# Two box-filter similarity layers on eight cores: spare matmuls at two stage starts, raw sums and a transpose moved, a copy moved ahead, float32 t for two more blocks, an early join four blocks later

## The chip, the cores and the metric

The kernel runs on the 8 cores of one Trainium2 chip, each with its own slice of the data; no core waits for another. The metric is the device time of the slowest core in microseconds.

## The reference

`x` is (2, 256, 256, 384) float32. Two layers of the same form follow each other:

```python
WINDOW = (1, 5, 20); FILL = 1.0
# per layer: v = _gn(x), then x = x + conv(v)
def _gn(v, G=32, eps=1e-5):      # mean and variance over H, W and the 12 channels of a group
    ...
    return ((g - m) / jnp.sqrt(s + eps)).reshape(v.shape)
def conv(x):
    s = box_sum(box_sum(x, 1, w0), 2, w1)                       # width 5 along W
    num = box_sum(s * s, 3, w2)                                 # width 20 along C
    d = box_sum(box_sum(box_sum(x * x, 1, w0), 2, w1), 3, w2)
    ...                                                         # norm counts the pixels of the window
    return jnp.nan_to_num(num / (d * norm[None, :, :, None]), nan=FILL)
```

## The kernel before

Each core holds one image and a slab of 132 channels, transposed so that the pixels of a row lie on the 128 partitions. The 256 rows are 16 tiles of 16 rows (2.1 MB each), of which 7 fit in SBUF. A tile is a *visit* of four *blocks* of four rows: blocks 0 to 63 are layer 0, blocks 64 to 127 layer 1.

**A block.** TensorE (PE) does four groups of matmuls: `squares_summed` (band over W on the centred and squared rows, into `t_ps`, L707), `rows_summed` (band on the raw rows, into `s_ps`, L745), `den_summed` (window over C on t, into `den_ps`, L778) and `num_summed` (window over C on the squared s, into `num_ps`, L798). A float32 matmul stands in the trace as two instructions. ScalarE (ACT) takes t out of PSUM (`take_t`, L516), takes s (`take_s`, L524), makes the squares and computes 1/den as an exponential of a logarithm (L580, L586). VectorE (DVE) adds extra terms (`whole_den`, L967), refines the reciprocal (`approach` L924, `refine` L933), multiplies (`weigh`, L942) and measures the rows of the next layer's mean and variance (`bn_stats`, L839) between. GpSimd (POOL) centres rows (L377), cuts float32 values in bfloat16 thirds (L390, L398, L418) and adds the ratio to the tile (`add_ratio`, L408).

For most blocks t is cut into three bfloat16 parts: `top` by ACT, `mid` by DVE (`cut_mid`, L985), `low` by POOL (`cut_low`), and den is 24 bfloat16 matmuls. For the blocks in `PLAIN` ACT writes t as float32 and den is 8 float32 matmuls, with no cuts; there `squares_summed` of the next block waits for `t_taken` instead of `mid_cut`.

**Start of a layer.** DVE aggregates the statistics of every lane (`bn_aggr`, L871). A matmul with 1/128 everywhere spreads the mean over all partitions (L660), DVE forms `lane_dev` (three small operations, L875 to L877) and copies the mean into `mean_row` (L879), and a second such matmul gives the variance (L660 again). ACT takes its logarithm and exponential; DVE refines and copies `rstd_row`; PE transposes it (L680); DVE makes `rvar_col` from it, by which `take_t` scales. POOL waits for `mean_row` and then centres blocks 0, 1 and 2; ACT squares them, behind the logarithm in its queue. In layer 0 the two channels that the 128 partitions do not hold have sums of their own: `raw_extra_sums(0)` and `(1)` (L643) and `extra_sums` (L687), each of them matmuls with 512 columns, and `extra_terms` on DVE (L907 on); den of block 0 waits for these.

**Early statistics.** To shorten `bn_aggr`, the first `EARLY[layer]` tiles are joined ahead: `sum_early` (L846, L847), `take_gaps` (L854) and `join_early` (L863 to L865). In layer 1's case they stand behind blocks `JOIN_AT`, `JOIN_AT + 2` and `JOIN_AT + 4` of layer 0; in the load they stand behind tile `EARLY[0]` and the two next. Two of their operations have both inputs in SBUF: L854 and L865.

**Spare matmuls.** At the turn PE does `WARM_UP[0]` matmuls of 512 columns whose result nobody reads, between the last matmuls of layer 0 and the mean of layer 1 (L650), and `WARM_UP[1]` behind the transpose of the mean (L671).

The order on each engine is written out by hand; an engine works its queue in order, and semaphores tie the engines together.

## Time and profile before

| | us |
|---|---|
| three runs | 966.67, 967.87, 967.88 (median 967.87) |
| profiled execution, device time | 966.59 |
| its span, slowest core (core 6) | 964.6 |
| spans of the other cores | 962.7 to 963.8 |
| busy in the span | PE 834.7, DVE 835.7, ACT 733.3, POOL 719.0 |

The span runs from the first to the last instruction of the slowest core; the rest of the device time lies around it. The load of the input fills the first 110 us, layer 0 ends and layer 1 begins near 558 us. PE and DVE are both busy for 87% of the span.

### The profile page before, as it was taken

To read this page: it belongs to the slowest core of one execution; us is meant where nothing else is said; L and a number is where in the kernel's file an instruction comes from. 1 tells how busy PE (TensorE), PEld (TensorE's weight loads), DVE (VectorE), ACT (ScalarE), POOL (GpSimd) and SP (SyncE) were. 2 spreads that over 40 slices of the span, in tenths; PEclk is the share of its full clock that TensorE was granted. 3 is DMA by queue.
4 is the path that set the end of the run, shared out by engine and by line. 5 is a ranking of instruction groups with operands and counts; after the bars stand their busy time and mean duration, and the time that the engine had idled before them with its cause. 6 is when DMAs were issued, how large, how long until landed. Compare 5 with 4: busy or idle time off the path is not lost.

```text
span 964.6 us, 24118 instructions; the slowest of 8 cores (962.7 to 964.6 us)
## 1 busy us (share of the span) xinstructions
PE 834.7 (87%) x9962; PEld 820.6 (85%) x9962; DVE 835.7 (87%) x1145; ACT 733.3 (76%) x1262; POOL 719.0 (75%) x387
## 2 busy tenths in 40 slices
PE   0000399999999999999999989999999999999997
PEld 0000289999999999999999779999999999999997
DVE  4788867999999999999999958888888888888887
ACT  0000189888889888888877469999999999999984
POOL 0000158999999999999988557888888888888884
PEclk9999999999999999999999989999999999999998
DMA  9999502244455555200000002444444444222223
GB/s 276 342 338 339 170 2 91 55 161 170 159 181 181 182 181 181 91 2 2 2 2 2 1 1 92 181 181 181 182 181 170 182 169 183 80 92 81 92 81 147
DMA packets 9900, 129.84 MB, mean 135 GB/s; under 512 B 1216, under 2 KB 1472, under 8 KB 2240
## 3 DMA queue, kind: packets, MB, share of 16 engines
q1 hardware_dynamic: 9792, 128.31, 37.5%
q8 instruction: 79, 1.29, 0.5%
q14 instruction: 29, 0.24, 0.1%
HBM read 74.24 MB, written 54.07 MB: 133 GB/s over the span
## 4 chain that ended last, share of the span: by engine, by line
PE 76%; DVE 10%; DMA 9%; ACT 3%; issue 1%; POOL 0%; DVEq 0%; ACTq 0%
PE t_ps L707 22%; PE num_ps L798 21%; PE s_ps L745 17%; PE den_ps L778 14%; DMA tile<-x_dram 9%; DVE stats L839 4%; DVE den_ps L924 1%; DVE shared L933 1%; DVE shared L942 1%; ACT shared L580 1%; DVE mid L985 1%; ACT shared L586 1%; ACT square L505 1%; PE num_ps L643 1%; DVE lane_mv L871 0%
## 5 line engine op out<-in xcount | busy, mean ns | idle before, releaser
L418 POOL TENSOR_TENSOR low<-mid 128x1024 bf16<-128x1024 f32 (+3 forms) x128 | 239.2, 1869 | 68.5 <-DVE mid L985 68.5
L798 PE MATMUL num_ps<-band_c,sT 128*128 128x120 f32 (+1 forms) x2048 | 254.1, 277 | 3.4 <-DVE tile L958 1.7
L707 PE MATMUL t_ps<-band_w,square 128*128 128x130 f32 (+1 forms) x2048 | 251.8, 276 | 1.6 <-DVE mid L985 0.7
L798 PEld LDWEIGHTS num_ps<-band_c,sT 128*128 128x128 f32 (+1 forms) x2048 | 239.8, 193 | 3.7 <-issue 3.7
L707 PEld LDWEIGHTS t_ps<-band_w,square 128*128 128x128 f32 (+1 forms) x2048 | 238.8, 188 | 3.3 <-DVE mid L985 1.4
L516 ACT ACTIVATE top<-t_ps,rvar_col 128x512 bf16<-128x512 f32 (+1 forms) x252 | 170.2, 688 | 41.8 <-PE t_ps L707 27.9
L839 DVE BATCH_NORM_STATS2 stats<-tile 128x6 f32<-128x384 f32 (+2 forms) x367 | 167.4, 513 | 28.1 <-DMA tile<-x_dram 27.3
L924 DVE SCALAR_TENSOR_TENSOR den_ps<-den_ps,shared 128x960 f32<-128x960 f32 (+1 forms) x126 | 140.6, 1116 | 54.4 <-ACT shared L586 54.4
L408 POOL TENSOR_TENSOR tile<-tile,shared 128x960 f32<-128x960 f32 (+1 forms) x65 | 143.0, 2201 | 43.4 <-DVE shared L942 43.4
L745 PE MATMUL s_ps<-band_w,tile 128*128 128x130 f32 (+1 forms) x608 | 78.0, 282 | 111.4 <-DMA band_c<-bands_c_dram 111.1
L505 ACT ACTIVATE square<-tile,mean_row 128x384 f32<-128x384 f32 (+1 forms) x315 | 169.4, 603 | 0.0
L580 ACT ACTIVATE shared<-den_ps 128x480 f32<-128x480 f32 (+1 forms) x252 | 130.6, 551 | 50.6 <-DVE den_ps L967 50.5
L745 PEld LDWEIGHTS s_ps<-band_w,tile 128*128 128x128 f32 (+1 forms) x608 | 72.4, 194 | 111.6 <-DMA band_c<-bands_c_dram 111.1
L985 DVE SCALAR_TENSOR_TENSOR mid<-t_ps,rvar_col,top 128x1024 f32<-128x1024 f32 (+3 forms) x128 | 161.4, 1262 | 4.9 <-ACT top L516 4.5
L390 POOL TENSOR_TENSOR rows_mid<-tile 128x960 f32<-128x960 f32 (+1 forms) x90 | 164.3, 1825 | 0.0
L398 POOL TENSOR_TENSOR rows_low<-rows_mid 128x960 bf16<-128x960 f32 (+1 forms) x90 | 164.3, 1825 | 0.0
L778 PE MATMUL den_ps<-band_b,top 128*128 128x120 bf16 (+1 forms) x1000 | 158.1, 214 | 3.3 <-DVE shared L933 2.8
L778 PE MATMUL den_ps<-band_b,low 128*128 128x120 bf16 (+1 forms) x1000 | 157.9, 213 | 0.0
L778 PE MATMUL den_ps<-band_b,mid 128*128 128x120 bf16 (+1 forms) x1000 | 157.8, 213 | 0.0
L524 ACT ACTIVATE sT<-s_ps,less_col,rstd_col 128x1024 f32<-128x1024 f32 (+1 forms) x128 | 153.0, 1195 | 0.0
L933 DVE SCALAR_TENSOR_TENSOR shared<-den_ps,shared 128x960 f32<-128x960 f32 (+1 forms) x126 | 139.5, 1107 | 4.3
L586 ACT ACTIVATE shared<-shared 128x480 f32<-128x480 f32 (+1 forms) x252 | 132.7, 581 | 0.0
(95 smaller groups left out, 1233.4 us busy)
## 6 DMA issues: line engine op xcount, KB each, us to landing
tile<-x_dram SPq DMA_DIRECT2D x24, 2112.0 KB, 27.9
out_dram<-tile SPq DMA_DIRECT2D x15, 2112.0 KB, 7.2
first_layer_out<-tile SPq DMA_DIRECT2D x9, 2112.0 KB, 15.7
tile<-first_layer_out SPq DMA_DIRECT2D x9, 2112.0 KB, 9.5
tile<-x_dram SPq DMA_DIRECT2D x2, 1056.0 KB, 37.2
out_dram<-tile SPq DMA_DIRECT2D x3, 528.0 KB, 2.6
out_dram<-tile SPq DMA_DIRECT2D x2, 264.0 KB, 2.1
band_w<-bands_w_dram SPq DMA_DIRECT2D x1, 512.0 KB, 37.4
```

The source lines that it names most:

```text
L390: nc.gpsimd.tensor_tensor(rows_mid[k % 2][:, :, 0:n], rows, top_half_rows(rows), ALU.subtract).then_inc(rows_mid_cut, 1)
L398: nc.gpsimd.tensor_tensor(rows_low[k % 2][:, :, 0:n], mid_rows, top_half_rows(mid_rows), ALU.subtract).then_inc(rows_low_cut, 1)
L418: nc.gpsimd.tensor_tensor(low[q % 2][0:n, bank], mid[q % 2][0:n, bank], top_half(mid[q % 2][0:n, :])[:, bank], ALU.subtract).then_inc(low_ ...
L505: nc.scalar.activation(square[visit % 2][:, :, c], rows[:, :, c], ACT.Square, scale=-1.0, bias=mean_row[:, CG * k:CG * k + 1]).then_inc(ti ...
L516: nc.scalar.activation(into[q % 2][0:n, bank], t_ps[0:n, bank], ACT.Copy, scale=rvar_col[0:n, :]).then_inc(t_taken, 1)
L524: nc.scalar.activation(sT[q % 2][0:n, :], s_ps[0:n, :], ACT.Square, bias=less_col[0:n, :], scale=rstd_col[0:n, :]).then_inc(s_taken, 1)
L707: last = nc.tensor.matmul(t_ps[0:n, into:into + WN], square[visit % 2][:, e * BSEG + (2 * b + r) * HALVES + j, 0:n], band_w[:, 1, j, at:at ...
L745: last = nc.tensor.matmul(s_ps[0:height, into:into + WN], part, band, start=(r == 0 and j == 0 and i == 0), stop=(r == 1 and j == HALVES - ...
L778: last = nc.tensor.matmul(sums[:, b * BANK + s * m:b * BANK + (s + 1) * m], part, band[0:n, at:at + m], start=(s == 0 and i == 0), stop=(s ...
L798: last = nc.tensor.matmul(num_ps[:, b * BANK + s * m:b * BANK + (s + 1) * m], sT[q % 2][0:n, pixels], band_c[0:n, at:at + m], start=(s == ...
L839: last = nc.vector.bn_stats(stats[:, k, column * 6:(column + 1) * 6], tile[:, :, CG * k:CG * (k + 1)])
L985: nc.vector.scalar_tensor_tensor(mid[q % 2][0:n, bank], t_ps[0:n, bank], rvar_col[0:n, :], top[q % 2][0:n, bank], ALU.mult, ALU.subtract). ...
```

## The change

Six edits: (1) `WARM_UP` gets a first entry of 7: so many spare matmuls at the very start of PE's queue, when tile 14 has landed; the entry for the turn goes from 6 to 9. (2) `raw_extra_sums(0)` stands ahead of the mean's matmul, `raw_extra_sums(1)` takes its old place, and nothing is left between the squares and `extra_sums`. (3) `turn_deviations`, the transpose of `rstd_row`, stands between the two banks of the first block's squares instead of ahead of both. (4) The copy of `mean_row` stands ahead of the three `lane_dev` operations. (5) `PLAIN` takes in blocks 61 and 62. (6) `EARLY` goes from 11 and 12 tiles to 12 and 13, and `JOIN_AT` from 52 to 56.

```diff
-PLAIN = [63, 64]
-JOIN_AT = 52
+PLAIN = [61, 62, 63, 64]
+JOIN_AT = 56
-EARLY = [11, 12]
-WARM_UP = [6, 1]
+EARLY = [12, 13]
+WARM_UP = [7, 9, 1]
...
             def _(pe):
+                pe.wait_ge(constants_set, 1)
+                pe.wait_ge(*arrived(WHOLE - 1))
+                for _ in range(WARM_UP[0]):
+                    nc.tensor.matmul(t_ps[:, 0:BANK], over_p[:], tiles[(WHOLE - 1) % SLOTS][:, 0:4, 0:P],
+                                     start=True, stop=True)
                 pe.wait_ge(consts_landed, 64)
-                pe.wait_ge(constants_set, 1)
...
                     rows_summed(layer * NBLOCK)
-                    if layer == 1:
+                    if layer == 0:
+                        raw_extra_sums(0)
+                    else:
                         pe.wait_ge(refined, after(NBLOCK - 2))
-                        warm_up(WARM_UP[0])
+                        warm_up(WARM_UP[1])
...
                     turn_means(layer)
                     if layer == 0:
-                        raw_extra_sums(0)
+                        raw_extra_sums(1)
...
                     finish_sums(layer)
+                    squares_summed(start, range(1))
                     turn_deviations(layer)
-                    squares_summed(start)
+                    squares_summed(start, range(1, 2))
                     if layer == 0:
-                        raw_extra_sums(1)
                         extra_sums()
...
                     dve.wait_ge(sums_given, 3 * layer + 1)
+                    nc.vector.tensor_copy(mean_row[:].rearrange("p (k c) -> p k c", c=CG),
+                                          mean_ps.unsqueeze(2).to_broadcast([P, GROUPS, CG])).then_inc(mean_ready, 1)
                     link(nc.vector.tensor_tensor(lane_dev[:, 0, :], mean_l, mean_ps, ALU.subtract))
                     link(nc.vector.tensor_tensor(lane_dev[:, 0, :], lane_dev[:, 0, :], lane_dev[:, 0, :], ALU.mult))
                     nc.vector.tensor_tensor(lane_dev[:, 1, :], lane_dev[:, 0, :], var_l, ALU.add
                                             ).then_inc(sums_asked, 1)
-                    nc.vector.tensor_copy(mean_row[:].rearrange("p (k c) -> p k c", c=CG),
-                                          mean_ps.unsqueeze(2).to_broadcast([P, GROUPS, CG])).then_inc(mean_ready, 1)
```

PE's queue from its first instruction in the program. A row is a line of the kernel, the operation, what it writes and reads, its size and how many follow each other. Before:

```order
1 L745 MATMUL s_ps<-band_w,tile 128x130 x8
2 L660 MATMUL den_ps<-lane_mv,over_p 128x11
3 L660 MATMUL den_ps<-lane_dev,over_p 128x11
4 L676 MATMUL den_ps<-identity,mean_row 128x128
5 L643 MATMUL num_ps<-shared,band_w 128x512 x2
6 L680 MATMUL den_ps<-identity,rstd_row 128x128
7 L707 MATMUL t_ps<-band_w,square 128x130 x8
8 L643 MATMUL num_ps<-shared,band_w 128x512 x2
```

The same place now (the lines stand six lower in the file behind the new code):

```order
1 L639 MATMUL t_ps<-tile,over_p 128x512 x7
2 L751 MATMUL s_ps<-band_w,tile 128x130 x8
3 L647 MATMUL num_ps<-shared,band_w 128x512 x2
4 L666 MATMUL den_ps<-lane_mv,over_p 128x11
5 L666 MATMUL den_ps<-lane_dev,over_p 128x11
6 L682 MATMUL den_ps<-identity,mean_row 128x128
7 L647 MATMUL num_ps<-shared,band_w 128x512 x2
8 L713 MATMUL t_ps<-band_w,square 128x130 x4
```

Seven spare matmuls stand first, the first raw sums moved ahead of the mean (row 4), the second ones ahead of the squares, and the squares are cut in two banks around the transpose of `rstd_row`.

DVE's queue at the end of block 60 and the start of block 61, the last visit of layer 0. Before:

```order
504 L942 SCALAR_TENSOR_TENSOR shared<-num_ps,shared 128x960
505 L839 BN_STATS stats<-tile 128x6 x3
506 L967 TENSOR_TENSOR den_ps<-den_ps,extra_addden 128x2x4x2
507 L985 SCALAR_TENSOR_TENSOR mid<-t_ps,rvar_col,top 128x1024
508 L839 BN_STATS stats<-tile 128x6 x2
```

And now:

```order
500 L948 SCALAR_TENSOR_TENSOR shared<-num_ps,shared 128x960
501 L845 BN_STATS stats<-tile 128x6 x3
502 L869 TENSOR_REDUCE outer_sum<-lane_gap 128x11
503 L870 MEMSET stats 128x11
504 L871 SCALAR_TENSOR_TENSOR stats<-outer_sum,inner_sum 128x11
505 L973 TENSOR_TENSOR den_ps<-den_ps,extra_addden 128x2x4x2
506 L845 BN_STATS stats<-tile 128x6 x2
```

The join came in between the measuring of block 60 and `whole_den` of block 61, and the cut of block 62's t is gone. 

POOL's queue around `add_ratio` of block 60 (the 128x8x120 row). Before:

```order
190 L418 TENSOR_TENSOR low<-mid 128x1024
191 L390 TENSOR_TENSOR rows_mid<-tile 128x1024
192 L408 TENSOR_TENSOR tile<-tile,shared 128x8x120
193 L418 TENSOR_TENSOR low<-mid 128x1024
194 L398 TENSOR_TENSOR rows_low<-rows_mid 128x1024
```

And now:

```order
190 L390 TENSOR_TENSOR rows_mid<-tile 128x1024
191 L408 TENSOR_TENSOR tile<-tile,shared 128x8x120
192 L398 TENSOR_TENSOR rows_low<-rows_mid 128x1024
```

The cuts of t of blocks 61 and 62 are gone, so the low cut of block 63's rows follows the add directly.

## Rows read from the trace of the kernel before

**Rows 1.** The page's first line.

```profile
span 964.6 us, 24118 instructions; the slowest of 8 cores (962.7 to 964.6 us)
```

**Rows 2.** Timeline, end of the load: start us, us, engine, line, operation [idle before].

```profile
101.05 0.39 DVE L863 TENSOR_REDUCE outer_sum<-lane_gap 128x11 f32<-128x242 f32 x1
101.50 0.16 DVE L865 SCALAR_TENSOR_TENSOR stats<-outer_sum,inner_sum 128x11 f32<-128x11 f32 x1
...
102.19 10.87 DVE L839 BATCH_NORM_STATS2 stats<-tile 128x6 f32<-128x384 f32 x33 [0.53 <-DMA tile<-x_dram]
...
111.15 3.83 PE L745 MATMUL s_ps<-band_w,tile 128*128 128x130 f32 x16 [111.15 <-DMA band_c<-bands_c_dram]
113.09 2.23 DVE L871 BATCH_NORM_AGGREGATE lane_mv<-stats 128x2 f32<-128x39 f32 x11
```

**Rows 3.** Timeline, start of layer 0, same columns.

```profile
115.37 0.60 PE L660 MATMUL den_ps<-lane_mv,over_p 128*128 128x11 f32 x2 [0.39 <-DVE lane_mv L871]
...
116.50 0.28 DVE L879 COPY mean_row<-den_ps 128x132 f32<-128x132 f32 x1
...
116.63 0.60 PE L660 MATMUL den_ps<-lane_dev,over_p 128*128 128x11 f32 x2 [0.67 <-DVE lane_dev L877]
116.86 4.82 POOL L377 TENSOR_TENSOR square<-tile,mean_row 128x512 f32<-128x512 f32 x3 [116.42 <-DVE mean_row L879]
...
117.33 3.49 PE L643 MATMUL num_ps<-shared,band_w 128*128 128x512 f32 x4
...
118.33 0.62 ACT L489 ACTIVATE square<-square 128x512 f32<-128x512 f32 x1
...
120.77 1.95 PE L707 MATMUL t_ps<-band_w,square 128*128 128x130 f32 x16
...
121.92 1.52 ACT L516 ACTIVATE top<-t_ps,rvar_col 128x512 bf16<-128x512 f32 x2 [1.84 <-PE t_ps L707]
...
122.56 1.88 PE L643 MATMUL num_ps<-shared,band_w 128*128 128x512 f32 x4
...
127.91 0.75 DVE L907 TENSOR_SCALAR extra_addden<-den_ps,rvar_one 128x512 f32<-128x512 f32 x1 [3.68 <-PE den_ps L687]
...
131.85 1.03 ACT L580 ACTIVATE shared<-den_ps 128x480 f32<-128x480 f32 x2 [1.47 <-DVE den_ps L967]
```

**Rows 4.** Chain, den of blocks 50, 52 and 58: start us, us, what.

```profile
455.90 1.26 PE den_ps L778 x24
...
468.83 1.27 PE den_ps L778 x24
...
511.17 1.43 PE den_ps L778 x24
```

**Rows 5.** Timeline, VectorE and GpSimd, gaps and join.

```profile
489.80 2.25 DVE L854 TENSOR_TENSOR lane_gap<-stats,lane_mean 128x264 f32<-128x264 f32 x1
...
504.20 2.22 POOL L408 TENSOR_TENSOR tile<-tile,shared 128x960 f32<-128x960 f32 x1 [0.33 <-DVE shared L942]
...
504.97 1.49 DVE L865 SCALAR_TENSOR_TENSOR stats<-outer_sum,inner_sum 128x11 f32<-128x11 f32 x1
```

**Rows 6.** Timeline, VectorE, approach of block 60 and refinement of block 61.

```profile
527.86 1.17 DVE L924 SCALAR_TENSOR_TENSOR den_ps<-den_ps,shared 128x960 f32<-128x960 f32 x1 [0.89 <-ACT shared L586]
...
536.25 1.16 DVE L933 SCALAR_TENSOR_TENSOR shared<-den_ps,shared 128x960 f32<-128x960 f32 x1
```

**Rows 7.** Timeline at the turn, and one window with the granted clock (PEclk).

```profile
549.20 5.31 PE L650 MATMUL den_ps<-band_w 128*128 128x512 f32 x12
...
557.97 0.60 PE L660 MATMUL den_ps<-lane_mv,over_p 128*128 128x11 f32 x2 [3.46 <-DVE lane_mv L871]
...
559.47 6.71 POOL L377 TENSOR_TENSOR square<-tile,mean_row 128x480 f32<-128x480 f32 x4 [5.35 <-DVE mean_row L879]
...
561.85 3.14 PE L707 MATMUL t_ps<-band_w,square 128*120 128x130 f32 x16
...
core 6: us, PE busy (x) PEld busy (x) DVE busy (x) ACT busy (x) POOL busy (x), PEclk, DMA share, GB/s
558.00:562.00 4.00, 3.33 (x9) 2.04 (x10) 1.54 (x8) 1.26 (x4) 2.53 (x3) 0.50 0.00 0
```

More of the change, by code:

```diff
@@ L662, in finish_sums @@
                     if layer == 0:
-                        raw_extra_sums(0)
+                        raw_extra_sums(1)
                     else:
                         pe.wait_ge(refined, after(NBLOCK - 1))
-                        warm_up_near(WARM_UP[1])
+                        warm_up_near(WARM_UP[2])
                 def warm_up_near(times):
@@ L689, in extra_sums, with squares_summed @@
                         last.then_inc(extra_summed, 1)
-                def squares_summed(q):
+                def squares_summed(q, banks=range(2)):
                     n = IN[q // NBLOCK]
@@ L700, in squares_summed @@
                         pe.wait_ge(refined, after(NBLOCK - 1))
-                    for b in range(2):
+                    for b in banks:
                         wait_squared(pe, q, b)
```

## The prediction

> **What bounds the kernel now.** I read the page first: a span of 964.6 us [rows 1]. The profiled execution took 966.59 us, so about 2 us lie around the span. It is close to the lowest of the three runs (966.67) and 1.3 under their median (967.87). Then I read the chain of waits around the three places that the change touches, and the timelines there. In the long stretches TensorE (PE) sets the pace: blocks 50 and 52 of the first layer begin their den 12.93 us apart, 6.46 per block, and nothing stands between its matmuls [rows 4]. Nothing in those stretches is changed. The change lives where PE waits: the end of the load, the last twelve blocks of layer 0, and the turn to layer 1. All times below are of the slowest core. M is the end of the matmul that spreads the mean: 115.97 in layer 0 [rows 3] and 558.57 at the turn [rows 7].
>
> **End of the load.** VectorE (DVE) measures without a pause from 102.19 to 113.06 and then aggregates until 115.32 [rows 2]: that is the chain. The early join is now one tile later. Before, it ran in a gap in front of that stretch (from 101.05 to 101.66, 0.6 us); now it falls inside it, where DVE has no gap: +0.58. The eleven aggregations read 33 instead of 39 values. Nothing shows that slope; it lies between 0 and 6/39 of 2.23 = 0.34, and the slope between an operation of 11 elements (0.16) and one of 242 (0.39), 1.0 ns per element [rows 2], gives -0.07. The mean's matmul took 0.60 at a cold clock; PE is warm now, and I take 0.2 off. Sum: **+0.3**.
>
> The seven spare matmuls begin when tile 14 lands, at 102.1, and DVE's own measuring begins then too. Their size is that of the raw sums. At the cold price of 3.49/2 = 1.7 per matmul they would last to 114.0, at the warm price of 1.88/2 = 0.94 [rows 3] to 108.7. PE may start its rows at 111.15 [rows 2] at the earliest. I take the clock to rise part-way: rows, 1.9 us warm, then two raw matmuls, 1.8, end near 115.1, and the mean is asked for at 115.8. So they hide under DVE. Cold to their end, they would make M 1.9 late.
>
> **Start of layer 0.** Before: PE did two raw matmuls cold (3.49), then the transposes and all squares, then two raw ones warm (1.88) and the extra sums, and DVE's extra terms began at 127.91 = M+11.9 [rows 3]. Two of those matmuls go ahead of M, under DVE; the other two run warm in place of the cold ones. That alone is worth 1.7 on the way to the extra sums, and the clock some 1.6 more.
>
> Against it stands the copy of mean_row, now ahead of the three lane_dev operations. POOL starts centring 0.08 after the copy's end [rows 3], so at M+0.39 instead of M+0.89. The second lane_dev operation (squaring, two inputs in SBUF) can start at about M+0.43: 0.03 for the semaphore, 0.2 each for the copy and the first operation (before, the three operations put the copy's start at M+0.53 [rows 3]). What happens to such a DVE operation while POOL works is shown at the early join: an 11-element operation with both inputs in SBUF took 1.49 us at 504.97, while POOL's add ran from 504.20 to 506.42; it ended 0.04 behind POOL [rows 5]. The same operation with POOL idle took 0.16 [rows 2]. The 264-element subtraction took 2.25 [rows 5]. Operations with one operand in PSUM do not show it: the approach of block 60, of 960 elements, took 1.17 [rows 6].
>
> POOL's three centring instructions take 4.82 without a gap [rows 3], so about 1.2, 1.2 and 2.4. If DVE gets in between them, the squaring ends at M+1.65, the addition with var waits for the second instruction and ends at M+2.9, and the matmul of the variance, at M+0.66 before, starts at M+2.95. Behind it in PE's queue stand transpose, raw sums and all squares; behind its logarithm in ACT's queue stand the squares of block 0 (before, the first was ready at 118.95, 1.7 behind the end of the variance's matmul at 117.23 [rows 3]). Step by step: matmul to 3.35, raw sums to 5.25, bank 0 of the squares to 6.2, transpose 6.45, column ready 6.85, first take of t at M+6.9 (before 121.92 = M+5.95), bank 1 to 7.4, extra sums (3.45: from 124.44 to 127.9 [rows 3]) to M+10.85 against 11.9. ACT starts 0.95 later but had 1.47 idle ahead of its first logarithm of den at 131.85 [rows 3], plus short waits; the two meet. Worth **-1.1**. Between bounds: no hold -3.2; held only by the first instruction -2.2.
>
> **Weighing a rule.** On the row, the DVE operation that came second waited for the whole POOL instruction. The Trainium skill, SBUF — State Buffer, section "SBUF: two separate sides", says that whichever of the two starts first holds the shared ports for its whole instruction and that this concerns a DVE operation with two SBUF inputs. By that rule the copy placed first speaks against this change, and the hold falls on the second and third lane_dev operations and not on the first, which reads PSUM. Taken to the letter, the order of the starts decides between the forecast and rival A, 966.0 or 963.7.
>
> **Blocks 52 to 62.** Sums, gaps and join lie on DVE, which keeps up with PE but has little to spare. Before, they made PE's den of block 58 start at 511.17 instead of 468.83 + 6 x 6.46 = 507.6 [rows 4]: 3.5 lost. Moved four blocks later, PE runs free until den of block 56 (468.83 + 25.86 = 494.69). Then the same chain of 511.17 - 468.83 = 42.34 ends with the refinement of block 61, at 537.0. Block 60 measures two groups more than block 56 did, but POOL's add of the block starts with them, so they only shorten its hold on the join: no difference. Before, that refinement ended at 537.41 [rows 6]. Worth **-0.4**, not 3.5, since the last visit is DVE's anyway.
>
> Plain blocks 61 and 62: DVE loses two cuts and POOL two. But in block 60 DVE already sat idle 0.89 behind that cut, waiting for ACT's logarithm and exponential [rows 6]; in block 61 cut and measuring end with ACT's work. Gain 0. PE pays float32: 16 instructions near 1.9 against 24 in 1.27 [rows 3, 4], +0.6 in each of two blocks. It is covered by DVE's weighing (of the kind that takes 1.2) and two or three measured groups between one refinement and the next block's den; without that cover it is 1.2.
>
> **Turn.** Six spare matmuls ended at 554.5, and the clock fell: granted 0.50 from 558 to 562, and the squares took 3.14 instead of 1.95 [rows 3, 7]. Nine last 5.31 x 9/6 = 8.0, to 557.2, under the aggregation; the mean's matmul started at 557.97 [rows 7]. That warms it (-0.2), and the aggregation saves 0.06. Then the same hold: POOL's first two are about 1.15 long here (6.71 for one, one, two and two halves); the variance's matmul starts at M+2.8, the spare one ends at 4.4, bank 0 at 5.3, the transpose at 5.5, bank 1 at 6.5, against 564.99 = M+6.4 before [rows 7]. Net **-0.1**. Without a hold -1.9, with one instruction's hold -1.0.
>
> **Sum.** +0.3 - 1.1 - 0.4 - 0.1 = -1.3. Against the profiled 966.59 that is 965.3, against the median 966.6; since its runs stand in two spots, I say **966.0**.
>
> **Rivals.**
> A. *One hold instead of two.* The squaring slips in before POOL takes the ports (0.04 us decide). Then the variance is 1.2 earlier in both layers: layer 0 -2.2 + 0.3, turn -1.3, blocks -0.4: -3.6, 963.7.
> B. *No hold.* Against it stands the 11-element row. -3.2 + 0.3 - 0.4 - 1.9 = -5.2, 962.1.
> C. *Held twice and cold again.* With PE idle from M+0 to M+2.9 the clock can fall, as it did at the turn after 3.5 idle. Raw sums and bank 0 at half speed cost up to 2.5 in layer 0 and 2.1 at the turn: up to 970.6, about half of it likely, 968.
> D. *Slower: DVE does not get between POOL's instructions.* In the rows of before POOL had nothing to do behind the instruction that held DVE. Now it has: 4.82 us in layer 0 (variance +2.7), 6.71 at the turn (four instructions [rows 7], +4.7), and after the add of block 60 the low cut of rows stands ready, since the cut of block 62 between them is gone (+1.9). Together +9.3: 975. It decides once it holds at the turn alone.
> E. *Spare matmuls overrun* in the cold: +1.9 at the start, 967.9.
>
> **How the numbers follow.** Forecast 0.40, A 0.27, B 0.08, C 0.12, D 0.10, E 0.03. The measurement cannot tell less than 0.2%, 1.9 us, from no change. Faster by more: A, B and a little of the forecast, 0.41. Slower by more: D, most of C, 0.19. Within: 0.40. The range from 963.2 to 969.8 leaves out B and D; the forecast's own is 965 to 967.5, from the spread of cores (1.9) and runs (1.2).
>
> **What the profile after would show.** PE's first row at tile 14, its rows_sum near 1.9 instead of 3.83, M near 116.3. The second and third lane_dev operations far over 0.17 us, each ending with a POOL centring; if each stays at 0.17, B. The variance's matmul 2.9 behind M. Extra terms at M+10.8. Den of block 58 at once behind its rows, no wait of 1.4; the join at block 60 near 0.5 long and ending with POOL's add. After the turn, squares near 2 us and a granted clock of 1.0. I am wrong if the hold is absent or is never released between POOL's instructions, or if the join after the load meets a gap in DVE.

## The result, and the profile after

| | before | after |
|---|---|---|
| median of 7 runs each, us | 966.67 (965.96 to 967.88) | 969.90 (969.11 to 970.72) |
| ratio to before, 95% interval | 1 | 1.0031 (1.0019 to 1.0042) |
| span, slowest core | 964.6 | 968.0 |
| lowest and highest span of the others | 962.7, 963.8 | 965.0, 967.3 |

The changed kernel is 3 us slower, and the interval of the ratio lies above 1; I had forecast 1.9 us less than the median of the first three runs of before, with 969.8 as the upper end of the range. The page's first line and its line of busy times:

```profile
span 968.0 us, 24122 instructions; the slowest of 8 cores (965.0 to 968.0 us)
...
PE 844.3 (87%) x9966; PEld 824.3 (85%) x9966; DVE 835.7 (86%) x1143; ACT 732.1 (76%) x1262; POOL 714.6 (74%) x385
```

PE is busy for 9.6 us more (the ten added spare matmuls among it); DVE is unchanged. That says nothing of where the 3 us are. The end of the load answers to [rows 2], core 2 (timeline; the line numbers are six higher than before):

```profile
102.80 5.16 DVE L845 BATCH_NORM_STATS2 stats<-tile 128x6 f32<-128x384 f32 x11 [0.77 <-DMA tile<-x_dram]
102.91 8.29 PE L639 MATMUL t_ps<-tile,over_p 128*128 128x512 f32 x14 [102.91 <-DMA tile<-x_dram]
107.87 0.41 DVE L869 TENSOR_REDUCE outer_sum<-lane_gap 128x11 f32<-128x264 f32 x1
108.33 0.16 DVE L871 SCALAR_TENSOR_TENSOR stats<-outer_sum,inner_sum 128x11 f32<-128x11 f32 x1
...
111.20 2.05 PE L751 MATMUL s_ps<-band_w,tile 128*128 128x130 f32 x16
113.09 1.88 PE L647 MATMUL num_ps<-shared,band_w 128*128 128x512 f32 x4
114.38 1.93 DVE L877 BATCH_NORM_AGGREGATE lane_mv<-stats 128x2 f32<-128x33 f32 x11
116.36 0.39 PE L666 MATMUL den_ps<-lane_mv,over_p 128*128 128x11 f32 x2 [1.39 <-DVE lane_mv L877]
```

The join (107.87 to 108.49) has moved in between two groups of measuring. The aggregation starts 11.58 behind the first measuring instead of 10.90, and takes 1.93 instead of 2.23. PE is warm: its rows take 2.05 instead of 3.83. It is done with the raw sums at 114.97 and idle for 1.39.

The start of layer 0, answering to [rows 3]. M, the end of the mean's matmul, is 116.75 here:

```profile
116.79 0.30 DVE L881 COPY mean_row<-den_ps 128x132 f32<-128x132 f32 x1 [0.48 <-PE den_ps L666]
117.00 0.16 DVE L883 TENSOR_TENSOR lane_dev<-lane_mv,den_ps 128x11 f32<-128x11 f32 x1
117.17 4.80 POOL L377 TENSOR_TENSOR square<-tile,mean_row 128x512 f32<-128x512 f32 x3 [116.72 <-DVE mean_row L881]
117.19 1.26 DVE L884 TENSOR_TENSOR lane_dev<-lane_dev 128x11 f32<-128x11 f32 x1
118.49 1.19 DVE L885 TENSOR_TENSOR lane_dev<-lane_dev,lane_mv 128x11 f32<-128x11 f32 x1
119.73 0.60 PE L666 MATMUL den_ps<-lane_dev,over_p 128*128 128x11 f32 x2 [2.98 <-DVE lane_dev L885]
...
120.42 3.62 PE L647 MATMUL num_ps<-shared,band_w 128*128 128x512 f32 x4
```

The second and third `lane_dev` operations, on 11 elements, take 1.26 and 1.19 us; the first, which reads PSUM, takes 0.16. And behind its wait of 2.98 PE does the small matmul in 0.60 instead of 0.39 and the raw sums in 3.62 instead of 1.88. Four windows over this place (columns as in [rows 7]) have the clock:

```profile
112.00:116.00 4.00, 2.97 (x16) 1.67 (x14) 3.97 (x20) 0.00 (x0) 0.00 (x0) 1.00 0.00 0
116.00:120.00 4.00, 0.66 (x4) 0.57 (x5) 3.12 (x6) 0.00 (x0) 2.83 (x3) 0.66 0.00 0
120.00:124.00 4.00, 4.00 (x8) 1.93 (x9) 1.11 (x6) 2.77 (x6) 1.97 (x1) 0.50 0.00 0
124.00:127.00 3.00, 3.00 (x21) 2.44 (x20) 1.63 (x7) 1.45 (x3) 0.00 (x0) 0.99 0.00 0
```

The clock is 2.4 GHz up to 116 and 1.2 GHz for the whole time from 120 to 124. Shorter windows of the same core have it at 1.00 from 116.5 to 117, at 0.63 from 117 to 118 and at 0.50 from 118 to 119: it fell about 0.5 us behind M. That is sooner than the variance's matmul would have started without any hold (M+0.67 in before), so in this core the fall did not need the long wait; what share the wait has is left to the experiments. The chain of waits leads through the same operations as before to den of block 0:

```profile
129.50 0.76 DVE extra_addden L913
...
133.44 1.03 ACT shared L580 x2
```

The extra terms begin at M+12.75, against M+11.94 before and M+10.85 in the forecast; the first logarithm of den, at M+16.7 here, is the mark that I use below for the length of this stretch.

The last blocks of layer 0 in the chain of waits, answering to [rows 4, 5, 6]:

```profile
496.27 1.27 PE den_ps L784 x24
...
533.48 0.54 DVE stats L871
...
537.51 1.16 DVE shared L939
```

From den of block 56, which nothing delays now, to the end of the refinement of block 61 it is 538.67 - 496.27 = 42.40; 42.34 was forecast. The join's last operation takes 0.54, where it took 1.49.

The turn, answering to [rows 7], in the timeline. M is 559.39:

```profile
557.18 1.77 DVE L877 BATCH_NORM_AGGREGATE lane_mv<-stats 128x2 f32<-128x33 f32 x10
559.00 0.39 PE L666 MATMUL den_ps<-lane_mv,over_p 128*128 128x11 f32 x2 [0.63 <-DVE lane_mv L877]
...
559.83 1.19 DVE L884 TENSOR_TENSOR lane_dev<-lane_dev 128x11 f32<-128x11 f32 x1
561.06 1.12 DVE L885 TENSOR_TENSOR lane_dev<-lane_dev,lane_mv 128x11 f32<-128x11 f32 x1
562.23 0.60 PE L666 MATMUL den_ps<-lane_dev,over_p 128*128 128x11 f32 x2 [2.84 <-DVE lane_dev L885]
...
564.63 1.94 PE L713 MATMUL t_ps<-band_w,square 128*120 128x130 f32 x8
...
566.58 1.66 PE L713 MATMUL t_ps<-band_w,square 128*120 128x130 f32 x8
```

The nine spare matmuls took 7.89, from 550.49 to 558.38, and the mean's matmul behind them is warm: 0.39 instead of 0.60. Then it waits for 2.84 behind the two held operations and comes back cold: the banks of the squares take 1.94 and 1.66 (1.12 and 1.05 in a kernel that is warm there, bridge below), and they end at M+8.85 instead of M+6.4 before.

**Where 3 us come from.** I cut each of the eight cores' traces at four marks: M, the first logarithm of den of layer 0, the end of the aggregation at the turn, and the first logarithm of layer 1. Medians over the cores, after against before: the start of layer 0 takes 16.7 against 15.8 (+0.9), the blocks and the aggregation behind them 425.5 against 426.07 (-0.57), the turn from M to the logarithm 11.55 against 9.1 (+2.45). With +0.2 at the end of the load (+0.68 for the join, -0.30 for the aggregation, -0.21 for the mean's matmul) that is +3.0.

### The profile page after: what moved, and what is told of

Same layout as the page of the kernel before. It is cut to its first block, busy times and chain, and to the rows that moved or that the text cites. A ratio compares the mean times of both kernels' runs of the same rounds, so it can differ in the third digit from the quotient of the medians.

```text
span 968.0 us, 24122 instructions; the slowest of 8 cores (965.0 to 968.0 us)
## 1 busy us (share of the span) xinstructions
PE 844.3 (87%) x9966; PEld 824.3 (85%) x9966; DVE 835.7 (86%) x1143; ACT 732.1 (76%) x1262; POOL 714.6 (74%) x385
## 4 chain that ended last, share of the span: by engine, by line
PE 77%; DMA 9%; DVE 9%; ACT 3%; issue 1%; POOL 0%; DVEq 0%; ACTq 0%
PE t_ps L713 22%; PE num_ps L804 22%; PE s_ps L751 18%; PE den_ps L784 14%; DMA tile<-x_dram 9%; DVE stats L845 3%; DVE den_ps L930 1%; DVE shared L939 1%; ACT shared L580 1%; DVE shared L948 1%; ACT shared L586 1%; ACT square L505 1%; DVE mid L991 0%; DVE lane_mv L877 0%; PE den_ps L693 0%
## 5 line engine op out<-in xcount | busy, mean ns | idle before, releaser
L418 POOL TENSOR_TENSOR low<-mid 120x1024 bf16<-120x1024 f32 (+3 forms) x126 | 235.1, 1867 | 71.1 <-DVE mid L991 71.1
L516 ACT ACTIVATE top<-t_ps,rvar_col 128x512 bf16<-128x512 f32 (+1 forms) x248 | 167.6, 688 | 39.8 <-PE t_ps L713 23.6
L991 DVE SCALAR_TENSOR_TENSOR mid<-t_ps,rvar_col,top 120x1024 f32<-120x1024 f32 (+3 forms) x126 | 158.8, 1261 | 4.4 <-ACT top L516 4.2
L784 PE MATMUL den_ps<-band_b,top 128*128 128x120 bf16 (+1 forms) x984 | 155.4, 213 | 2.0 <-DVE shared L939 1.4
L784 PE MATMUL den_ps<-band_b,low 128*128 128x120 bf16 (+1 forms) x984 | 155.3, 213 | 0.0
L784 PE MATMUL den_ps<-band_b,mid 128*128 128x120 bf16 (+1 forms) x984 | 155.2, 213 | 0.0
L751 PE MATMUL s_ps<-band_wb,tile 128*128 128x130 bf16 x720 | 127.4, 220 | 0.0
L751 PE MATMUL s_ps<-band_wb,rows_low 128*128 128x130 bf16 x720 | 127.1, 219 | 0.0
```

What stands on the lines that cost most here:

```text
L418: nc.gpsimd.tensor_tensor(low[q % 2][0:n, bank], mid[q % 2][0:n, bank], top_half(mid[q % 2][0:n, :])[:, bank], ALU.subtract).then_inc(low_ ...
L516: nc.scalar.activation(into[q % 2][0:n, bank], t_ps[0:n, bank], ACT.Copy, scale=rvar_col[0:n, :]).then_inc(t_taken, 1)
L751: last = nc.tensor.matmul(s_ps[0:height, into:into + WN], part, band, start=(r == 0 and j == 0 and i == 0), stop=(r == 1 and j == HALVES - ...
L784: last = nc.tensor.matmul(sums[:, b * BANK + s * m:b * BANK + (s + 1) * m], part, band[0:n, at:at + m], start=(s == 0 and i == 0), stop=(s ...
L991: nc.vector.scalar_tensor_tensor(mid[q % 2][0:n, bank], t_ps[0:n, bank], rvar_col[0:n, :], top[q % 2][0:n, bank], ALU.mult, ALU.subtract). ...
```

## The experiments

My theory of the result was: the copy placed first lets POOL start ahead of two DVE operations with both inputs in SBUF, which costs about 2 us of hold at each of the two starts; the wait then lets PE's clock fall, which costs about 2 more at each. Rivals were that the clock falls at this place anyway (then only the hold is to be had back), that it falls for want of work before M, and that another edit of the six is to blame. Every kernel is compared with the kernel before on the same chip; that one took 966.2 to 968.4 us on the four chips used, so ratios are compared here and not times. The stretches run from M to the first logarithm of den (layer 0) and to the first logarithm of layer 1, over all eight cores:

| kernel | ratio to before (95%) | layer 0, us | layer 1, us |
|---|---|---|---|
| before | 1 | 14.4 to 17.2 | 8.2 to 9.7 |
| after | 1.0031 (1.0019, 1.0042) | 16.2 to 17.6 | 10.4 to 11.7 |
| copy_only | 1.0051 (1.0038, 1.0064) | 17.8 to 19.2 | 10.4 to 11.8 |
| copy_back | 0.9965 (0.9953, 0.9977) | 12.7 or 13.9 | 7.8 to 9.6 |
| in_psum | 0.9975 (0.9964, 0.9985) | 12.8 or 14.2 | 7.4 to 9.0 |
| bridge | 0.9985 (0.9976, 0.9995) | 14.84 to 14.86 | 9.34, 9.35 |
| psum_bridge | 0.9939 (0.9926, 0.9953) | 12.81, 12.82 | 7.44, 7.45 |
| short_centring | 0.9994 (0.9985, 1.0004) | 13.8 to 16.4 | 9.6 to 10.8 |
| raw_undone | 0.9988 (0.9978, 0.9999) | 14.4 to 17.1 | 7.8 to 9.4 |
| bank_undone | 0.9959 (0.9944, 0.9974) | 12.7, one 13.9 | 7.8 to 9.0 |
| no_start_spares | 0.9970 (0.9958, 0.9983) | 12.7 | 7.8 to 9.3 |
| early_undone | 0.9960 (0.9948, 0.9973) | 12.7, one 13.9 | 7.8 to 9.6 |
| plain_undone | 0.9967 (0.9955, 0.9979) | 12.7 or 13.9 | 7.8 to 9.2 |
| tail_spares | 0.9933 (0.9920, 0.9945) | 12.82 | 7.45, 7.46 |

**The copy alone, out and in.** First the change without its fourth edit:

```diff
-                    nc.vector.tensor_copy(mean_row[:].rearrange("p (k c) -> p k c", c=CG),
-                                          mean_ps.unsqueeze(2).to_broadcast([P, GROUPS, CG])).then_inc(mean_ready, 1)
                     link(nc.vector.tensor_tensor(lane_dev[:, 0, :], mean_l, mean_ps, ALU.subtract))
...
                                             ).then_inc(sums_asked, 1)
+                    nc.vector.tensor_copy(mean_row[:].rearrange("p (k c) -> p k c", c=CG),
+                                          mean_ps.unsqueeze(2).to_broadcast([P, GROUPS, CG])).then_inc(mean_ready, 1)
```

> The changed kernel with the copy of mean_row behind the three lane_dev operations again; all other edits stay. Theory 1 (the copy first lets GpSimd start, its centring holds two VectorE operations, TensorE idles about 3 us and its clock falls): the second and third lane_dev take 0.17 us each again, the variance's matmul starts 0.65 behind M in both layers, the squares of the first block run at full clock, extra terms start at M+8.6 instead of M+12.7, the squares at the turn end at M+4.8 instead of M+8.8. About 8 us less than the changed kernel, near 962, clearly below the kernel before. Theory 2 (the copy's place is nearly free, the loss lies in the join, the float32 blocks or the spare matmuls): within 1 us of the changed kernel, 969 to 970.

Then the kernel before, with only the copy moved ahead:

> The kernel before with only the copy of mean_row moved ahead of the three lane_dev operations. Theory 1: both are held as in the changed kernel, the variance's matmul starts 2.9 behind M instead of 0.65, TensorE is cold there anyway, and each layer's start is 2 to 3 us later: 4 to 6 us slower than the kernel before, near 971.5. Theory 2: within 1 us of the kernel before.

Without the move of the copy the change is faster than before by 0.35%, 3.4 us; with it slower by 3. The move alone makes the kernel before 0.51% slower, 4.9 us. So one edit of the six costs 6.4 us in their company, and the other five bring 3.4. In copy_back the three operations take 0.17 each (the second and third are shown), and in this core PE is warm behind them (timeline, core 0):

```profile
114.85 0.17 DVE L882 TENSOR_TENSOR lane_dev<-lane_dev 128x11 f32<-128x11 f32 x1
115.05 0.17 DVE L883 TENSOR_TENSOR lane_dev<-lane_dev,lane_mv 128x11 f32<-128x11 f32 x1
...
115.28 0.39 PE L666 MATMUL den_ps<-lane_dev,over_p 128*128 128x11 f32 x2 [0.67 <-DVE lane_dev L883]
...
115.67 1.88 PE L647 MATMUL num_ps<-shared,band_w 128*128 128x512 f32 x4
```

Not every core stays warm. The raw sums take 2.8 to 3.35 in five of the eight cores, and the first bank of squares at the turn 2.06 instead of 1.12 in four. So the rival that the clock falls at this place anyway is right for about half of the cores: the copy's move spread the fall to all eight cores and made it cost more, it did not bring it about alone.

**Copy first, no held operation.** The squaring and the addition are given an operand in PSUM (`var_work` lies there), at the price of one more small operation:

```diff
+                    gap = var_work[:, 1, :]
+                    nc.vector.tensor_tensor(gap, mean_l, mean_ps, ALU.subtract)
                     link(nc.vector.tensor_tensor(lane_dev[:, 0, :], mean_l, mean_ps, ALU.subtract))
-                    link(nc.vector.tensor_tensor(lane_dev[:, 0, :], lane_dev[:, 0, :], lane_dev[:, 0, :], ALU.mult))
-                    nc.vector.tensor_tensor(lane_dev[:, 1, :], lane_dev[:, 0, :], var_l, ALU.add
+                    link(nc.vector.tensor_tensor(gap, gap, lane_dev[:, 0, :], ALU.mult))
+                    nc.vector.tensor_tensor(lane_dev[:, 1, :], gap, var_l, ALU.add
```

> The changed kernel with the copy still first, but the gap between lane mean and mean held in PSUM as well, so that no lane_dev operation has both inputs in SBUF; one small subtraction more. Theory 1, with the hold falling only on operations with two SBUF inputs: none is longer than 0.2 us while GpSimd centres, the variance's matmul starts about 1.0 behind M, the time is that of copy_back or up to 0.8 us less, near 961.5. If the hold falls on any small VectorE operation beside GpSimd: about 970 as the changed kernel. Theory 2: about 970 too.

The timeline of core 0, with POOL at work from 114.74 on:

```profile
114.74 4.81 POOL L377 TENSOR_TENSOR square<-tile,mean_row 128x512 f32<-128x512 f32 x3 [114.30 <-DVE mean_row L881]
114.85 0.18 DVE L886 TENSOR_TENSOR den_ps<-den_ps,lane_dev 128x11 f32<-128x11 f32 x1
115.06 0.17 DVE L887 TENSOR_TENSOR lane_dev<-den_ps,lane_mv 128x11 f32<-128x11 f32 x1
```

The same arithmetic, at the same place, under the same POOL instruction, takes 0.18 and 0.17 instead of 1.26 and 1.19. It is the pair of SBUF inputs that is held, and not the place in the queue. That is how the Trainium skill has it (SBUF — State Buffer, section "SBUF: two separate sides"): the pair of ports is locked for a whole instruction, against a DVE operation whose inputs are both in SBUF. The trace agrees, on both sides of the condition. The time was not what I had expected: 0.10% above copy_back, though within the intervals, where I had said the same or up to 0.8 us less. Here the clock fell behind the mean's matmul in three of eight cores in layer 0 and in seven at the turn.

**PE kept busy through the hold.** The change as it is, with three spare matmuls of 512 columns behind the mean's:

```diff
                         nc.tensor.matmul(ps, over_p[:], lanes, start=True, stop=True).then_inc(sums_given, 1)
+                        if part == 0:
+                            if layer == 1:
+                                pe.wait_ge(refined, after(NBLOCK - 1))
+                            warm_up_near(3)
```

> The changed kernel with three more spare matmuls of 512 columns between the mean's and the variance's matmul in both layers (result not read). The holds stay; only TensorE's idle time is filled. Theory 1: the variance's matmul starts 2.9 behind M as before, but the matmuls behind it are at full clock (raw sums 1.9 instead of 3.6 us, the turn's squares 2 instead of 3.2): 3 to 4 us less than the changed kernel, near 966. If the clock does not fall for want of work there: no gain. Theory 2: no gain.

Timeline of core 2, start of layer 0 (its M is 114.14) and turn:

```profile
113.99 2.82 PE L681 MATMUL t_ps<-band_w 128*128 128x512 f32 x6
...
114.58 1.26 DVE L888 TENSOR_TENSOR lane_dev<-lane_dev 128x11 f32<-128x11 f32 x1
...
117.51 1.88 PE L647 MATMUL num_ps<-shared,band_w 128*128 128x512 f32 x4
...
125.04 0.75 DVE L917 TENSOR_SCALAR extra_addden<-den_ps,rvar_one 128x512 f32<-128x512 f32 x1 [1.94 <-PE den_ps L697]
...
554.52 0.39 PE L666 MATMUL den_ps<-lane_mv,over_p 128*128 128x11 f32 x2 [0.62 <-DVE lane_mv L881]
...
560.44 1.05 PE L717 MATMUL t_ps<-band_w,square 128*120 128x130 f32 x8
```

The hold is as long as in after, but all behind it is warm, in all eight cores, and their stretches agree within 0.02 us. The extra terms begin at M+10.90. So the clock is worth 1.0031 - 0.9985 = 0.46%, 4.4 us, by itself, without any of the hold removed. PE still idles for 0.33 to 1.46 ahead of the mean's matmul of layer 0, so want of work before M does not bring the clock down alone. The forecast had M+10.85 for the extra terms, and at the turn M+6.5 for the end of the squares, where bridge has 561.49 - 554.91 = 6.58.

**Both removed.** in_psum and one spare matmul where bridge has three:

> in_psum with one more spare matmul between the mean's and the variance's matmul in both layers (0.86 us at full clock, in an idle time of 0.95). In in_psum the cores fell in two groups: the first logarithm of den 12.8 or 14.2 behind M in layer 0, and 7.4 or 8.7 to 9.0 at the turn. If the slower group is the one whose clock fell in that idle time, all cores come to 12.8 and 7.4 and the slowest core gains up to 2.5: near 961, below copy_back. If it is something else, or the short idle time ahead of the mean's matmul does it, the two groups stay and the time is that of in_psum, 963.4.

Timeline of core 0; the variance's matmul follows the spare one without idle time:

```profile
115.01 1.10 PE L681 MATMUL t_ps<-band_w 128*128 128x512 f32 x2
116.11 0.39 PE L666 MATMUL den_ps<-lane_dev,over_p 128*128 128x11 f32 x2
```

0.9939: against bridge, the hold is worth another 0.46%, 4.4 us, and against in_psum the one spare matmul 0.36%, 3.5 us. From the changed kernel there are two ways to this one. With the clock first, each step gives 0.46%; with the hold first (in_psum) it is 0.56% and then 0.36%, as a shorter wait also leaves some cores warm. The two causes are about equal in size. Against copy_back, which has no hold either, psum_bridge is 0.26% lower, 2.5 us. Cores that are warm in both gain 0.3 of it (12.8 for 12.7, and 7.45 for 7.85); the rest is gained by the cores whose clock fell in copy_back.

**Shorter instructions on POOL.** In after, each centring of the first blocks is cut in two of half the size:

```diff
+                        cuts = 2 if q in FIRST else 1
+                        count = (part.stop - part.start) * PSEG // cuts
+                        for cut in range(cuts):
+                            a = part.start * PSEG + cut * count
...
-                                                ALU.subtract).then_inc(rows_centred, 1)
+                        done.then_inc(rows_centred, 1)
```

> The changed kernel with each of GpSimd's two centrings of a layer's first block in two instructions of half the size; nothing else changed, the copy still first. If VectorE waits for the GpSimd instruction at hand and gets in ahead of the next, the two held operations take about 0.65 us each instead of 1.26 and 1.19, the variance's matmul starts 1.7 behind M instead of 2.9, and TensorE idles 1.4 instead of 3: some cores stay warm. 2 to 3.5 us less than the changed kernel, near 966.5. If the hold is a fixed time or lasts until GpSimd has nothing left to do, the two operations stay near 1.2 us and the time near 969.5.

Timeline of core 0:

```profile
117.03 5.10 POOL L379 TENSOR_TENSOR square<-tile,mean_row 128x256 f32<-128x256 f32 x5 [116.58 <-DVE mean_row L884]
117.05 0.72 DVE L887 TENSOR_TENSOR lane_dev<-lane_dev 128x11 f32<-128x11 f32 x1
117.81 0.65 DVE L888 TENSOR_TENSOR lane_dev<-lane_dev,lane_mv 128x11 f32<-128x11 f32 x1
```

Each hold goes with the length of one POOL instruction, 0.72 and 0.65 for instructions half as long. POOL goes on without a gap, and yet DVE gets in behind each of its instructions: rival D is dead at both sizes. The kernel is 0.37% faster than after, more than the 1.1 us less of hold at each start, since PE's wait of 1.90 (2.98 in after) left the raw sums at 1.88 in three cores and at 2.9 to 3.1 in three more.

**The other edits, each undone in copy_back.**

The raw sums (raw_undone):

```diff
                     rows_summed(layer * NBLOCK)
-                    if layer == 0:
-                        raw_extra_sums(0)
-                    else:
+                    if layer == 1:
...
                     turn_means(layer)
                     if layer == 0:
-                        raw_extra_sums(1)
+                        raw_extra_sums(0)
...
                     if layer == 0:
+                        raw_extra_sums(1)
                         extra_sums()
```

The transpose between the banks (bank_undone):

```diff
-                    squares_summed(start, range(1))
                     turn_deviations(layer)
-                    squares_summed(start, range(1, 2))
+                    squares_summed(start)
```

> copy_back with both raw sums in their old places, the first behind the transpose of the mean, the second behind the squares, ahead of the extra sums. TensorE is warm, so two matmuls come back in front of the extra sums: 1.7 us on the way from M to the first logarithm of den, 14.4 instead of 12.7 in the warm cores, as core 1 of the kernel before had (14.4): 964.5. If TensorE is not on that path when it is warm: no change.

> copy_back with the transpose of rstd_row ahead of both banks of the first block's squares. With the copy behind, rstd_row is ready 2.6 behind M and the first bank's squares 3 to 4 behind M, so the transpose can go first at once: 0.1 us later for bank 0, the column ready up to 0.9 earlier, used only once bank 0 is done. No change in time within the measurement, the distances from M to the first logarithm within 0.4 of 12.7 and 7.85, to either side. Rival: the transpose between the banks is worth 1 us or more.

The raw sums are what the start of layer 0 gained by: a warm core without the move has 14.4, one with it 12.7, 1.7 us, as worked out. But only one of the eight cores of raw_undone is warm there: without the raw sums ahead of it, PE is idle for 1.9 to 2.9 before the mean's matmul. The kernels differ by 0.23%, 2.2 us. The transpose between the banks is worth nothing that can be measured; the ratios are 0.9959 and 0.9965.

Three numbers, one in each of the kernels no_start_spares, early_undone and plain_undone:

```diff
-WARM_UP = [7, 9, 1]
+WARM_UP = [0, 9, 1]
...
-EARLY = [12, 13]
-JOIN_AT = 56
+EARLY = [11, 12]
+JOIN_AT = 52
...
-PLAIN = [61, 62, 63, 64]
+PLAIN = [63, 64]
```

> copy_back without the seven spare matmuls at the start (first entry of WARM_UP 0). TensorE is then cold from its first row at 111.2: rows 3.8 instead of 2.0 and the raw sums that stand ahead of the mean 3.4 instead of 1.9, so the mean's matmul waits for them: M about 2.5 later, and the start of layer 0 behind it at 12.7 to 13.9 as before or up to 1.5 longer. 3 to 4 us slower than copy_back, near 966. Rival: if the clock rises within the rows anyway, less than 1 us.

> copy_back with EARLY 11 and 12 and JOIN_AT 52 again. By my sum the later join cost 0.6 at the load's end and gave 0.3 in the blocks, and the shorter aggregation gave 0.3 in each layer: 0.3 us slower than copy_back at most, not to be told from it in time; in the trace M 0.3 nearer to tile 14, and the stretch from the first logarithm of den to the end of the turn's aggregation 426.0 instead of 425.5. Rival: the later join is what cost the changed kernel its time, then 2 us or more less than copy_back.

> copy_back with PLAIN 63 and 64 again. By my sum the float32 blocks are free and gain nothing: the stretch up to the turn's aggregation stays at 425.5 within 0.2, since VectorE waits there for ScalarE's logarithm and exponential in either case, and the time that of copy_back. Rival 1: cuts matter on VectorE, 1 to 2.5 us slower. Rival 2: float32 den is on the path, 0.6 to 1.2 us faster.

no_start_spares was my miss: I had expected 3 to 4 us. PE's first work is then the rows, cold as before, but with the raw sums straight behind them (core 2):

```profile
109.46 3.80 PE L751 MATMUL s_ps<-band_w,tile 128*128 128x130 f32 x16 [109.46 <-DMA band_c<-bands_c_dram]
113.06 2.69 PE L647 MATMUL num_ps<-shared,band_w 128*128 128x512 f32 x4
115.59 0.29 PE L666 MATMUL den_ps<-lane_mv,over_p 128*128 128x11 f32 x2
```

The clock rises during the raw sums (2.69, between 3.6 cold and 1.88 warm). The mean's matmul, no longer waiting for DVE but for PE, starts 0.2 to 2.0 us behind the end of the aggregation instead of 0.05, and in layer 0 no core goes cold behind it: all have 12.7. I had not reckoned with that gain. The seven spares are worth the difference to copy_back, 0.05%, within the intervals.

early_undone has the stretch of blocks of the kernel before again (426.06 to 426.12 against 425.5), 0.6 us longer, and yet the same time as copy_back within the intervals: the end of the load is 0.4 shorter (0.68 less for the join, 0.30 more for the aggregation), and the 0.2 that is left is too small to be told. plain_undone has 425.44 to 425.53: the float32 t of blocks 61 and 62 does nothing, as worked out.

**The tail.** The last `num_summed` of the kernel comes behind an idle time of 1.74 and takes 2.0 us in some cores and up to 3.6 in others; so it does in psum_bridge (timeline, core 2):

```profile
949.47 2.90 PE L808 MATMUL num_ps<-band_c,sT 120*128 120x108 f32 x16 [1.74 <-DVE tile L970]
```

```diff
                     pe.wait_ge(s_taken, q + 1)
+                    if q == LAST[1]:
+                        for _ in range(2):
+                            nc.tensor.matmul(s_ps[:, 0:BANK], band_w[:, 0, 0, 0:P],
+                                             band_w[:, 0, :, :].rearrange("p j w -> p (j w)"), start=True, stop=True)
```

Nobody reads what these two write; the matmuls behind them begin the bank anew.

> psum_bridge with two more spare matmuls ahead of the last num of layer 1, in 1.74 us in which TensorE waits for VectorE (they write s_ps, which nobody reads again). In psum_bridge the last num took 2.0 us in the cores that stayed warm and 2.3 to 3.3 in those that did not, and the stretch from the turn's first logarithm to the end was 395.9 to 397.6. If the clock alone makes that difference, all cores come to 395.9 and the slowest core gains about 1: near 960. If the spread is of another cause: no change, 961.

It takes 2.04 in all cores now, so the clock made the spread (core 1):

```profile
951.58 2.04 PE L812 MATMUL num_ps<-band_c,sT 120*128 120x108 f32 x16
```

0.9933 is the lowest ratio of all, and the clock is 0.998 or more in every core. Against psum_bridge the difference is 0.06% and not to be told from nothing; both beat the kernel before by 0.6%, about 6 us, and the changed one by about 9.

## Why the prediction was wrong

**End of the load**, forecast +0.3: right in kind, with one term mis-sized. The join fell inside DVE's stretch (+0.68 for 0.58). The aggregation saved 0.30, not 0.07: I had taken the slope between two other operations, 1.0 ns per element, where 66 values less gave 4.5 ns each. That was near the upper bound of 0.34 that I had named, and the bound was the better guide, being of the operation itself. The spares hid under DVE: the mean's matmul still waited for the aggregation, with PE idle for 1.39, which excludes rival E.

**The hold** came as forecast. Two held operations, the first of the three not held; DVE comes in between POOL's instructions; the variance's matmul at M+2.98 for 2.95. Rivals A and B are excluded by two operations of 1.26 and 1.19 (A had one, B none), and rival D by their ending long before POOL's 4.80 are over.

**Start of layer 0**, forecast -1.1, and **turn**, forecast -0.1: here it failed, at the step that ran the raw sums and the squares warm behind the variance's matmul. I had the clock fall in rival C only and gave it 0.12, "about half of it likely". It came: raw sums 3.62 for 1.88 in layer 0 (the first bank of squares behind them took 1.19 for 1.12, nearly warm), squares at the turn to M+8.85 for M+6.5. Measured were +0.9 and +2.45. The price of C that I had written, 2.5 and 2.1, is near what bridge gives back (1.9 and 2.2). Had PE been kept warm, the forecast would have held in its sum: bridge's ratio of 0.9985 (0.9976 to 0.9995) is -1.4 us (-2.3 to -0.5) against -1.3. Its stretches are 1.0 shorter at the start of layer 0 (forecast 1.1) and 0.2 longer at the turn, where I had 0.1 shorter.

What should have told me: I used the row of the turn, where PE had been idle 3.46 and the clock then stood at 0.50 [rows 7], to price the spare matmuls of the change, and in the same breath let a new idle time of 2.9, with only one small matmul ahead of it, pass as harmless. The same cause had to have the same weight on both sides: the change had bought a warm engine and then let it stand idle. C deserved more chance than the forecast. My list of what would prove me wrong did not name it either; it stood only among what the profile would show, as squares near 2 us and a granted clock of 1.0 after the turn.

**Blocks 52 to 62**, forecast -0.4: measured -0.57, of which 0.27 is the aggregation at the turn (1.77 for 2.04; I had allowed 0.06 for it), so -0.3 for the blocks themselves. The chain of 42.34 was 42.40. Plain blocks 0, as forecast.

## What to carry to other kernels

An edit that lets one engine start earlier has to be read for what the early starter locks: here GpSimd gained 0.5 us and made two operations of 0.17 last 2.45 together; an operand in PSUM avoided that for one more operation of 0.16. A wait newly put on the path of TensorE has two prices, its own length and that of the clock behind it; here they were about equal, and the second was had back with one to three matmuls that nobody reads. Spare matmuls belong in the last gap ahead of the work that is to be warm, not only ahead of an earlier one.

## What the runs showed of the hardware

- **Two short idle times in a row can leave TensorE at the lower clock, in some cores and not in others.** In copy_back, core 1, PE idles 0.93 and 0.67 around the mean's matmul, and the raw sums behind it are cold:

```profile
114.95 0.39 PE L666 MATMUL den_ps<-lane_mv,over_p 128*128 128x11 f32 x2 [0.93 <-DVE lane_mv L877]
...
116.61 3.35 PE L647 MATMUL num_ps<-shared,band_w 128*128 128x512 f32 x4
```

  Its windows have the clock at 1.00 from 114 to 116 and at 0.54 behind:

```profile
114.00:116.00 2.00, 0.42 (x3) 0.30 (x2) 1.45 (x10) 0.00 (x0) 0.00 (x0) 1.00 0.00 0
116.00:118.00 2.00, 1.99 (x5) 1.28 (x6) 0.92 (x5) 1.41 (x4) 1.76 (x2) 0.54 0.00 0
```

  That is the two groups, 12.7 and 13.9, of the table: an identical program gave stretches 1.2 to 1.4 us apart in different cores. The length of the idle time does not sort them. Behind the mean's matmul it is 0.67 in all eight; ahead of it, core 6 idled 1.21 and stayed warm, core 7 idled 0.67 and went cold. At the turn all eight idle 0.62 to 0.63 and 0.67, and four go cold. With one of the two gone, none does: in no_start_spares PE is not idle ahead of the mean's matmul of layer 0, in psum_bridge not behind it (and up to 1.58 ahead), and all eight cores stay warm in both. What else decides is not settled by these runs.
- **The hold on VectorE is by the single GpSimd instruction**, even when the next one stands ready: 1.26 and 1.19 against instructions of 1.26, 0.72 and 0.65 against halves of 0.73.
- **The aggregation costs 4.5 ns per value** (11 operations that read 33 values take 1.93, 39 values 2.23; at the turn, 10 operations, 1.77 against 2.04), over four times the 1.0 ns per element that I had read between two other operations [rows 2].
